# DLRM tower: ScalarE takes one in four one-hot chunks in every job, and the engine orders are rearranged

### What does this kernel compute?

```python
e = jnp.stack([tbl_0[ids[:, 0]], ..., tbl_25[ids[:, 25]]], axis=1)       # 512 x 26 x 128
combined = jnp.concatenate([dense_features[:, None, :], e], axis=1)      # 512 x 27 x 128
interactions = jnp.einsum('bfd,bgd->bfg', combined, combined)
iu, ju = jnp.triu_indices(27, k=1)
z = jnp.concatenate([dense_features, interactions[:, iu, ju]], axis=1)
h = jnp.concatenate([z, dense_features], axis=1)                         # 512 x 607
h = jnp.maximum(h @ W_top1 + b_top1, 0.0)                                # 512
h = jnp.maximum(h @ W_top2 + b_top2, 0.0)                                # 256
y = h @ W_top3
```

### What does the change do?

- ScalarE makes the fourth chunk in all nine jobs, VectorE three. For the last five jobs the ids come by a broadcast DMA of 256 KB per job (late_ids), in a ring of two, issued by SyncE after the eighth table and between the weight loads.
- The distance |id - row| is written into the one-hot tile itself, and off_rows goes away.
- ScalarE's copies into embT write the features of one batch row next to one another and read PSUM with a stride; before they wrote one feature after another.
- col_ids is loaded from ScalarE's queue instead of SyncE's, and an idle copy on ScalarE stands before the first real one.
- The first gram waits for off_rows_set instead of shared_set.
- The three order lists are rearranged. Before, picks, turns and an ids step stood between all quarters of the first gram; now they are ordered gram0 gram1 turn5 gram2 pick4a gram3, the later ones likewise.

```diff
--- before.py
+++ after.py
@@ -41,7 +41,9 @@
 HOT_RING = 4
 PR = PICK_ROWS // CHUNKS
 
-SHARED_JOBS = len(EARLY)
+
+SPREAD_TWICE = len(EARLY)
+IDS_RING = 2
 PR16 = PR // 16 * 16
 
 TURN = 4
@@ -100,6 +102,7 @@
 KC = 3
 KROWS = KC * P
 WEIGHTS_AFTER = 8
+IDS_AFTER = 7
 H1 = 512
 H2 = 256
 N1 = H1 // P
@@ -129,24 +132,24 @@
 
 
 PE_ORDER = """
-    ids0 idq0 ids1 idq1 ids2 idq2 dense pick0a pick0b turn0 ids3 pick1a idq3 pick1b turn1 ids4 pick2a turn2
-    pick2b ids5 pick3a turn3 pick3b turn4 pick4a gram0 pick4b gram1 turn5 gram2 ids6 gram3 turn6 pick5a cols0
-    pick5b turn7 first0 ids7 first1 turn8 first2 ids8 first3 turn9 pick6a gram4 pick6b gram5 turn10 gram6
-    pick7a gram7 turn11 pick7b second0 cols1 second1 pick8a turn12 third0 pick8b first4 turn13 first5 first6
-    gram8 first7 turn14 gram9 gram10 gram11 second2 turn15 second3 gram12 cols2 third1 gram13 first8 turn16
-    first9 first10 gram14 first11 turn17 second4 gram15 second5 third2 cols3 taildense tailfirst0 tailfirst1
+    ids0 idq0 ids1 idq1 ids2 idq2 pick0a dense pick0b turn0 ids3 idq3 pick1a turn1 pick1b ids4 pick2a turn2
+    pick2b ids5 turn3 pick3a turn4 pick3b ids6 gram0 gram1 turn5 gram2 pick4a gram3 pick4b turn6 ids7 pick5a
+    cols0 pick5b first0 turn7 first1 first2 ids8 first3 turn8 pick6a second0 turn9 second1 gram4 third0 gram5
+    pick6b turn10 gram6 gram7 pick7a turn11 pick7b cols1 pick8a turn12 first4 pick8b first5 turn13 first6
+    gram8 first7 gram9 turn14 gram10 second2 gram11 second3 turn15 third1 cols2 gram12 first8 gram13 first9
+    turn16 first10 first11 gram14 second4 turn17 second5 gram15 third2 taildense cols3 tailfirst0 tailfirst1
     tailfirst2 second6 second7 third3
 """.split()
 ACT_ORDER = """
-    ahot0 split0 ahot1 split1 ahot2 ahot3 dense split2 ahot4 pick0 split3 turn0 ahot5 split4 pick1 split5
-    turn1 ahot6 split6 ahot7 turn2 split7 turn3 pick2 pick3 turn4 split8 pick4 turn5 split9 turn6 cols0 turn7
-    pick5 first0 turn8 turn9 first1 pick6 turn10 turn11 pick7 second0 second1 cols1 third0 turn12 pick8 turn13
-    first2 turn14 first3 turn15 second2 second3 cols2 third1 turn16 first4 first5 turn17 second4 second5
-    third2 cols3 first6 second6 third3
+    ahot0 ahot1 split0 ahot2 split1 ahot3 dense split2 pick0 ahot4 split3 turn0 ahot5 turn1 split4 pick1 ahot6
+    split5 ahot7 turn2 split6 pick2 turn3 split7 turn4 pick3 ahot8 ahot9 turn5 ahot10 ahot11 pick4 split8
+    turn6 split9 cols0 ahot12 pick5 ahot13 turn7 first0 ahot14 first1 ahot15 turn8 second0 turn9 second1
+    third0 ahot16 pick6 ahot17 turn10 turn11 pick7 cols1 turn12 pick8 first2 turn13 first3 turn14 second2
+    second3 turn15 third1 cols2 first4 turn16 first5 second4 turn17 second5 third2 cols3 first6 second6 third3
 """.split()
 DVE_ORDER = """
-    hot0 hot1 rest0 rest1 hot2 hot3 rest2 hot4 rest3 hot5 rest4 hot6 rest5 hot7 rest6 hot8 rest7 hot9 hot10
-    hot11 rest8 weights fold0 hot12 hot13 hot14 hot15 rest9 hot16 hot17 fold1 fold2 fold3 tailfirst tailsecond
+    hot0 hot1 rest0 hot2 rest1 hot3 rest2 hot4 rest3 hot5 rest4 hot6 rest5 hot7 rest6 hot8 rest7 hot9 hot10
+    hot11 fold0 weights hot12 rest8 rest9 hot13 hot14 hot15 hot16 fold1 hot17 fold2 fold3 tailfirst tailsecond
 """.split()
 
 
@@ -158,7 +161,7 @@
                     *(["ab".index(number[-1])] if number[-1:] in ("a", "b") and number else []))
 
 
-def dlrm_program(nc, dense, ids_rows, ids_cols, tables, tail_rows, w1, w2, small, out):
+def dlrm_program(nc, dense, ids_rows, ids_cols, late_ids, tables, tail_rows, w1, w2, small, out):
     with ExitStack() as ctx:
         def sb(name, shape, dt):
             return ctx.enter_context(nc.sbuf_tensor(name, shape, dt))
@@ -177,7 +180,7 @@
         chunk_row = sb("chunk_row", [P, CHUNKS], I32)
         chunk_rows = sb("chunk_rows", [P, CHUNKS], F32)
         less_rows = sb("less_rows", [P, CHUNKS], F32)
-        off_rows = sb("off_rows", [P, 2, 2 * JOB_COLS], F32)
+        late_ids_sb = sb("late_ids_sb", [P, IDS_RING, 2 * JOB_COLS], I32)
         dense_sb = sb("dense_sb", [P, TILES, EMB], F32)
         emb = sb("emb", [P, EMB_RING, TURN, EMB], F32)
         embT = sb("embT", [P, BATCH, FEATS], F32)
@@ -196,6 +199,7 @@
         h1 = sb("h1", [P, N1, P], F32)
         h2 = sb("h2", [P, N2, P], F32)
         y_sb = sb("y_sb", [P, TILES], F32)
+        idle = sb("idle", [P, 1], F32)
         b1 = small_sb[:, 0:N1]
         b2 = small_sb[:, N1:N1 + N2]
         w3 = small_sb[:, N1 + N2:N1 + 2 * N2]
@@ -229,6 +233,7 @@
         ids_rounded = sem("ids_rounded")
         ident_rounded = sem("ident_rounded")
         ids_spread = sem("ids_spread")
+        late_ids_in = [sem(f"late_ids_in{j}") for j in range(SPREAD_TWICE, NJOBS)]
         dense_in = sem("dense_in")
         w1_dense_in = sem("w1_dense_in")
         w1_pairs_in = sem("w1_pairs_in")
@@ -282,11 +287,20 @@
                 w2_rows = w2[c * P:(c + 2) * P].rearrange("(c p) n -> p c n", p=P)
                 weight_loads.append((w2_sb[:, c:c + 2], w2_rows, w2_in))
             sp.dma_start(row_ids[:], ids_rows).then_inc(row_ids_in, 16)
-            sp.dma_start(col_ids[:], ids_cols).then_inc(col_ids_in, 16)
+            def load_ids(j):
+                n = j - SPREAD_TWICE
+                if n >= IDS_RING:
+                    sp.wait_ge(off_rows_set, HALVES * (j - IDS_RING + 1))
+                sp.dma_start(late_ids_sb[:, n % IDS_RING], late_ids[n:n + 1].to_broadcast([P, 2 * JOB_COLS])
+                             ).then_inc(late_ids_in[n], 16)
+
             for x in range(NLOADS):
                 if x >= TABLE_RING:
                     sp.wait_ge(lo_set, x - TABLE_RING + 1)
                 load_table(sp, x)
+                if x == IDS_AFTER:
+                    for j in range(SPREAD_TWICE, SPREAD_TWICE + IDS_RING):
+                        load_ids(j)
                 if x == 1:
                     sp.dma_start(dense_sb[:], dense).then_inc(dense_in, 16)
                     sp.dma_start(small_sb[:], small).then_inc(small_in, 16)
@@ -294,6 +308,8 @@
             for n, (dst, src, loaded) in enumerate(weight_loads):
                 sp.wait_ge(hot_set, WEIGHTS_AFTER + n)
                 sp.dma_start(dst, src).then_inc(loaded, 16)
+                if n % 2 == 1 and SPREAD_TWICE + IDS_RING + n // 2 < NJOBS:
+                    load_ids(SPREAD_TWICE + IDS_RING + n // 2)
 
             sp.wait_ge(y_out, TILES)
             sp.dma_start(out, y_sb[:]).then_inc(out_stored, 16)
@@ -384,7 +400,7 @@
                         pe.wait_ge(hi_set, x + 1)
                     if n == 0:
                         pe.wait_ge(hot_set, HALVES * j + half + 1)
-                    if n == 0 and j < SHARED_JOBS:
+                    if n == 0:
                         pe.wait_ge(shared_set, HALVES * j + half + 1)
                     for c in range(HALF):
                         pe.matmul(pick_bank[j][:, at], table_hi[0:PR, SLOT[x], half * HALF + c], hot[:, c],
@@ -407,7 +423,7 @@
                 if quarter == 0:
                     pe.wait_ge(picked_out, jobs_of_tile(t)[-1] + 1)
                     if t == 0:
-                        pe.wait_ge(shared_set, HALVES * SHARED_JOBS)
+                        pe.wait_ge(off_rows_set, HALVES * SPREAD_TWICE)
                     else:
                         pe.wait_ge(folded, t * NFOLDS)
                 for g in range(quarter * GROUPS // 4, (quarter + 1) * GROUPS // 4):
@@ -504,8 +520,8 @@
                     nc.scalar.copy(cols[:, f0 // TURN], turn_ps[:].rearrange("p (f q r) -> p q r f", f=TAIL_FEATS, q=QUADS)
                                    ).then_inc(turned_out, 1)
                     return
-                nc.scalar.copy(embT[:, t * P:(t + 1) * P, f0:f1].rearrange("p b f -> p f b"),
-                               turn_ps[:, 0:(f1 - f0) * P].rearrange("p (f b) -> p f b", f=f1 - f0)
+                nc.scalar.copy(embT[:, t * P:(t + 1) * P, f0:f1],
+                               turn_ps[:, 0:(f1 - f0) * P].rearrange("p (f b) -> p b f", f=f1 - f0)
                                ).then_inc(turned_out, 1)
 
             def split(x):
@@ -520,16 +536,19 @@
                 if k == 0:
                     act.wait_ge(less_rows_set, 1)
                     act.wait_ge(ones_set, 1)
-                act.wait_ge(shared_spread, j + 1)
-                if k >= 2:
-                    act.wait_ge(shared_set, k - 1)
-                nc.scalar.activation(off_rows[0:PR, half], gram_ps[0:PR, j % 2], ACT.Abs, bias=less_rows[0:PR, at:at + 1]
-                                     ).then_inc(off_rows_set, 1)
+                if j < SPREAD_TWICE:
+                    act.wait_ge(shared_spread, j + 1)
+                    ids = gram_ps[0:PR, j % 2]
+                else:
+                    act.wait_ge(late_ids_in[j - SPREAD_TWICE], 16)
+                    ids = late_ids_sb[0:PR, (j - SPREAD_TWICE) % IDS_RING]
                 if k >= HOT_RING:
                     act.wait_ge(hot_used, k - HOT_RING + 1)
+
```

(19 more changed lines are left out.)

### What does the profiler show before the change?

The page is one execution under the profiler, slowest core; times in us unless marked ns, Lnnn a source line. Parts: engine busy times, 40 slices in busy tenths (PEclk is TensorE's granted clock), DMA queues, the critical chain, the costliest instruction groups (busy, mean ns, idle before and its releaser), DMA issues.

```text
span 160.7 us, 3688 instructions
## 1 busy us (share of the span) xinstructions
PE 110.4 (69%) x1630; PEld 100.6 (63%) x1630; DVE 65.9 (41%) x113; ACT 58.9 (37%) x89; POOL 69.0 (43%) x74
## 2 busy tenths in 40 slices
PE   0489630053898772595699821495999994999793
PEld 0389420043698661583599711394999994999792
DVE  3899032052299995013399900076050002300510
ACT  4798010041978740036126220022063730334221
POOL 4787777770787777008375777106200000000000
PEclk9999955555569995569789985559699999699999
DMA  4968622114166696101114222101100000000000
GB/s 104 248 172 215 180 55 59 49 49 144 47 165 184 179 312 197 56 0 37 37 50 144 71 52 50 33 0 37 33 4 0 0 4 4 4 4 4 0 4 1
DMA packets 5977, 12.00 MB, mean 75 GB/s; under 512 B 1949, under 2 KB 2973, under 8 KB 5961
## 3 DMA queue, kind: packets, MB, share of 16 engines
q1 hardware_dynamic: 3784, 7.30, 16.4%
q0 software_dynamic: 2176, 4.46, 10.4%
HBM read 11.75 MB, written 0.00 MB: 73 GB/s over the span
## 4 chain that ended last, share of the span: by engine, by line
PE 46%; another core or an unknown queue 16%; issue 15%; ACT 11%; DMA 6%; DVE 4%; SPq 1%; ACTq 0%
PE gram_ps L417 11%; PE pick_ps L390 8%; PE pick_ps L395 7%; DMA table<-tbl 6%; PE mlp_ps L482 5%; PE turn_ps L338 5%; ACT table_hi L515 4%; PE mlp_ps L438 3%; ACT off_rows L526 2%; ACT embT L507 2%; ACT one_hot L531 2%; PE mlp_ps L434 1%; DVE pairs L643 1%; DVE one_hot L614 1%
## 5 line engine op out<-in xcount | busy, mean ns | idle before, releaser
L319 POOL DMA_INDIRECT emb<-tbl,row_ids x52 | 52.8, 1016 | 30.4 <-issue 14.6
L614 DVE TENSOR_SCALAR one_hot<-ids_ps,chunk_rows 125x512 fp32r<-125x512 f32 x64 | 43.0, 741 | 21.0 <-PE pick_ps L395 12.9
L417 PE MATMUL gram_ps<-embT 128*26 128x26 f32 x1024 | 18.7, 197 | 21.9 <-issue 19.8
L417 PEld LDWEIGHTS gram_ps<-embT 128*26 128x26 f32 x1024 | 13.8, 110 | 27.4 <-issue 24.3
L507 ACT COPY embT<-turn_ps 128x512 f32<-128x512 f32 (+1 forms) x14 | 15.8, 1129 | 24.5 <-PE turn_ps L338 15.0
L643 DVE STREAM_TRANSPOSE pairs<-gram_ps 128x128 f32<-128x128 f32 (+1 forms) x28 | 8.6, 308 | 39.3 <-PE gram_ps L417 38.5
L390 PE MATMUL pick_ps<-one_hot,table_hi 125*128 125x256 f32 x112 | 24.1, 349 | 0.6 <-issue 0.6
L620 DVE TENSOR_TENSOR table_lo<-table,table_hi 125x1024 fp32r<-125x1024 f32 x10 | 12.2, 1220 | 24.8 <-ACT table_hi L515 15.7
L395 PE MATMUL pick_ps<-one_hot,table_lo 125*128 125x256 f32 x112 | 22.2, 330 | 0.0
L319 POOL DMA_INDIRECT emb<-tail_rows,tail_ids x16 | 15.6, 972 | 13.8 <-PE turn_ps L338 9.5
L390 PEld LDWEIGHTS pick_ps<-one_hot,table_hi 125*128 125x128 f32 x112 | 20.0, 246 | 1.0 <-issue 0.9
(11 more groups left out here) (63 smaller groups left out, 92.9 us busy)
## 6 DMA issues: line engine op xcount, KB each, us to landing
table<-tbl SPq DMA_DIRECT2D x10, 448.0 KB
w_sb<-w SPq DMA_DIRECT2D x7, 256.0 KB
emb<-tbl,row_ids POOLq DMA_INDIRECT x52
table<-tbl SPq DMA_DIRECT2D x10, 52.0 KB
dense_sb<-dense SPq DMA_DIRECT2D x1, 256.0 KB
emb<-tail_rows,tail_ids POOLq DMA_INDIRECT x16
row_ids<-ids_rows SPq DMA_DIRECT2D x1, 55.0 KB, 1.9
col_ids<-ids_cols SPq DMA_DIRECT2D x1, 20.0 KB
```

Of the source, the lines that this page charges most:

```text
L319: pool.indirect_dma_start(emb[:, x % EMB_RING, f - f0], None, rows, bass.IndirectOffsetOnAxis(ap=ids, axis=0)).then_inc(rows_in[x], 16)
L417: mm = pe.matmul(gram_ps[q * SLOTS:q * SLOTS + TABLES, half, at:at + TABLES], embT[:, b, 0:TABLES], embT[:, b, 1:FEATS], start=True, stop= ...
L614: last = nc.vector.tensor_scalar(one_hot[0:PR, k % HOT_RING, c], ids_ps[j % 2][0:PR], chunk_rows[0:PR, at:at + 1], None, ALU.is_equal)
```

### How long did it take before?

| | before |
|---|---|
| median of three runs | 164.38 us |
| profiled execution, own time | 162.47 us |
| its span | 160.7 us |
| PE busy | 110.4 us (69%), 1630 matmuls |
| PE weight load busy | 100.6 us |
| DVE busy | 65.9 us (41%) |
| ACT busy | 58.9 us (37%) |
| POOL busy | 69.0 us (43%) |
| mean granted clock of TensorE | 0.806 of full speed |
| chain that ended last | PE 46%, another core or an unknown queue 16%, issue 15%, ACT 11%, DMA 6%, DVE 4% |
| DMA | 12.00 MB, 75 GB/s |

### What was expected?

The prediction took TensorE to bound the kernel, through a slow instruction stream as well as arithmetic. Gains of 0.5 (VectorE), 1.5 (copies), 1 (start) and 1 us (order) summed to 4 us, giving 160.4 us, range 153.0 to 167.5 us.

### What happened to the run time?

Change in run time: +1.0%.

The changed kernel took 164.62 us against 163.78 us (medians of 42 runs each); the ratio is 1.0103, 95% interval 1.0072 to 1.0133. Every ratio here is taken from the fast runs of both kernels, so it need not be that of the medians of all runs, which differ by 0.5% (0.84 us). By either measure the change is slower, by 0.5 to 1.0%. The forecast was 160.4 us.

What follows compares the result with a forecast made beforehand.

Steps and rivals of the forecast that it cites:

- The idle time before the gram is a slow instruction stream on which only the new orders act, and they win 1 us of its 19.8 us: TensorE's issue stalls before gram matmuls, 19.8 us: the new order may save or move several, taken as 1 us gained.
- the sign: Whole kernel: predicted faster, with chance 0.56 of over 1% faster, 0.20 within 1%, 0.24 of over 1% slower.
- A quarter that runs freely takes 0.88 us: TensorE's gram matmuls: a freely running quarter takes 0.88 us, so sixteen need about 14 us.
- Half-length copies on the chain give 1.5 us: ScalarE's turn and pick copies, 1.20 us down to 0.60 us each: worth about 1.5 us on the chain.
- Seven microseconds off VectorE give 0.5 us: One-hot work, ten chunks or some 7 us, leaves VectorE; little lies on the path, so 0.5 us is gained.
- A table load and an id load ahead give up to 1 us: Kernel start: the 1.28 us table load before the id cast and col_ids on another queue give up to 1 us.
- the rival: ScalarE's late chunks hold turns and pick copies; four 1.4 us holds, no order gain: near 168 us; over 1% slower: 0.24.

### Why was the prediction wrong?

The measured outcome was 164.62 us beside 163.78 us, ratio 1.0103 (1.0072 to 1.0133), where 160.4 us, a gain of about 4 us, was forecast.

**The main cause of the loss is the late part of the new orders; the largest piece of it in the traces is a gram quarter that now runs while gathers are issued.** With only that part put back to the old order, all else as in the change, the kernel took 162.99 us beside 163.45 us of the kernel before, ratio 1.0029 (0.9985 to 1.0073), against 1.0103 for the full change. The gram is issued in quarters of 64 short matmul records. The new order puts the second tile's last quarter right behind the one before it, while GpSimd still issues the four gathers that the turn before (TensorE's transposes of gathered rows, which free a buffer) set going; it takes 3.7 us there. In the kernel before and with the late order put back, a pick (one-hot products with a table) fills that time, the gathers are issued by then, and the quarter takes 0.7 us. Counted over the same steps, from the end of that turn to the end of the job's pick, the new order takes 12.5 us and the old one 10.1 us, so the net price is 2.4 us and not the 3 us of the one quarter. It also takes the layer-2 steps out from between the last picks, so that TensorE waits for ScalarE's copy there, and for VectorE's folds a second time. Lines of the wait list of the kernel after (total us, times, longest):

```profile
PE gram_ps L433 <- issue: 19.4, 28, 1.2
...
PE turn_ps L483 <- DVE pairs L666: 1.1, 2, 0.6
...
PE pick_ps L406 <- ACT embT L564: 0.7, 2, 0.5
```

These lengths are from single profiled runs, so they show where the time goes (the wait for folds was 0.5 us in the kernel before), and the ratios how much of it counts, about 1.2 us. Which piece of the late part costs how much was not timed by itself.

**The gain that was forecast did not come either.** Even with the late part put back the kernel was level with the one before. While the gathers run, TensorE is held up and not short of work: with each turn's rows loaded by one direct DMA in place of up to four indirect gathers, the old kernel took 117.49 us, ratio 0.7135, and the issue idle before its gram matmuls fell from 19.8 to 4.7 us. That what ScalarE and VectorE save falls into their waits is argued from this and not shown. It is not the whole answer, for with direct loads the change gains nothing either: 120.76 us with all of it, 124.52 us with the orders alone, 121.51 us with the rest under the old orders.

Step by step:

- *The idle time before the gram is a slow instruction stream on which only the new orders act, and they win 1 us of its 19.8 us.* This step failed, and it carried the sign. The idle time goes with what GpSimd does meanwhile: in seven traces every one of the 33 quarters of the first two tiles that met two or more gathers took 3.0 to 10.0 us, and the 23 others 0.7 to 1.7 us. The total stayed at 19.4 us, and the pauses moved with the quarters: the fourth quarter of the first tile fell from 5.1 to 1.0 us and the third rose from 1.3 to 3.3 us, as the third now meets the gathers, and the last of the second tile rose from 0.7 to 3.7 us. All sixteen quarters took 39.0 us before and 38.4 us after.
- *A quarter that runs freely takes 0.88 us.* That one ran mostly at the lower clock (mean granted clock 0.63 in its stretch). At full clock an undisturbed quarter takes 0.73 us, so sixteen need about 12 us and not 14 us.
- *Half-length copies on the chain give 1.5 us.* The length was right, 1198 to 659 ns. With the long copies put back the ratio was 1.0156 against 1.0103, which is 0.9 us with overlapping intervals, and 1.6 us by the medians. The term is of the right size as far as is known.
- *Seven microseconds off VectorE give 0.5 us.* VectorE's one-hot time fell from 43.0 to 36.6 us. Without the moved chunks the changed kernel stood at 1.0108 (1.0004 to 1.0213), with medians of 163.61 us beside 163.68 us, so neither a gain nor a loss of this size can be told.
- *A table load and an id load ahead give up to 1 us.* This term was too large. The load began at 1.44 instead of 1.69 us, and TensorE's first wait, for the rounded ids, fell from 3.7 to 3.5 us: 0.2 us. The load still has to end before the cast, and began only a quarter of a microsecond earlier.
- *ScalarE's in-order list holds turns and picks (the rival, near 168 us).* It did not make this loss: the moved work with the old orders gave 0.9966 (0.9900 to 1.0033). With direct loads the list shows, the other way round, as one wait of 2.37 us for a late chunk that stands behind two copies, in a kernel that took 121.51 us against 117.49 us. The rival's 168 us adds four holds of 1.4 us to the profiled 162.47 us; added to the median of 164.38 us, from which the forecast was taken, they give 170.0 us. Either lies above the stated range, which ends at 167.5 us.

The pauses among the gathers are not refills of TensorE's instructions as they happen. The Trainium skill ("Runtime: NRT & Kernel Launch", section "Instruction fetch mechanics") has an engine's instructions refilled in blocks of 16 KiB and calls the cost of crossing into a block mostly hidden. The trace agrees with the size, 13 packets and 0.21 MB on the instruction queue in each kernel. In the kernel after no packet moves on that queue from 109.2 to 118.2 us, where the two quarters pause six times for 0.3 to 1.2 us. Behind the last gather a refill can matter: in the kernel before, the one long pause of a gram quarter there, 2.2 us from 133.1 us, begins 0.2 us after such a packet, and the third tile's last quarter, where it falls, still took 3.4 us with direct loads; the six other packets there pass without an issue pause in TensorE's matmuls, which agrees with mostly hidden. No run moved a refill by itself, so this link is argued and not shown. What exactly in the gathers delays TensorE is open as well.

### What carries over to other kernels?

Before work is moved to an idle engine, look at what holds the busy one: here TensorE's idle time was "issue", and 47 us of the kernel went with the indirect gathers and none that could be measured with the moved chunks. A reordered list shifts pauses as easily as it removes them, so add up the same steps in both traces, look at what every other engine does during a slow piece, and put back one part of the order at a time. Here a run of small matmuls crept while GpSimd issued gathers, so a step that freed gathers was best followed by a pick, and the small matmuls kept for after them.

### What was not expected of the hardware?

- TensorE's semaphore updates can come long after its matmuls have ended by the profile: 16 us late in the kernel before (15.7 to 31.95 us) and 19 us late after (26.2 to 45.38 us), and at most 0.1 us late from 96 us on in both, or anywhere in the kernel before with direct loads. The profile shows it as another engine's wait on "remote".
- Replacing 68 indirect gathers by 18 direct DMAs of the same 4.46 MB raised the mean granted clock of TensorE from 0.806 to 0.985 and cut its busy time from 110.4 to 90.9 us with the same 1,630 matmuls.
- A run of 64 short gram matmul records that takes 0.73 us undisturbed took 3.0 to 10.0 us in each of 33 cases in which GpSimd ran two or more indirect gathers meanwhile.
- A ScalarE copy of 128x512 from PSUM takes 1198 ns when it writes with a stride of 27 elements and 659 ns when it writes four neighbours and reads with the stride instead.
